# A two-layer graph network: row- and line-gathered edge sets interleaved, the MLP's tail moved by one set, and row gathers that add in SBUF

**Trace summary.** How to read it: one execution, slowest core, us unless ns; L and a number is a source line. 1 busy time by engine, 2 the same in 40 slices (tenths; PEclk the granted TensorE clock), 3 DMA queues, 4 the chain that set the end, 5 groups by cost and what they waited for, 6 DMA issues and landing times. The chain is left out here.

```text
span 3993.2 us, 84941 instructions
## 1 busy us (share of the span) xinstructions
PE 3152.1 (79%) x27502; PEld 3034.0 (76%) x27502; DVE 2479.3 (62%) x4954; ACT 1388.7 (35%) x4243; POOL 2008.8 (50%) x1845
## 2 busy tenths in 40 slices
PE   0388888888888877999968888989987677777775
PEld 0387888877887877888867888888887677777775
DVE  2488888888888876777753333555544355555554
ACT  0366666666666662222212222223221111111111
POOL 1266666666666651212247777777777632222320
PEclk9989888898888888999989999999998888888887
DMA  9942222222222227888856666666654344444441
GB/s 380 392 181 101 101 101 103 103 104 102 102 101 103 101 113 261 272 282 269 280 172 202 201 201 204 198 199 199 201 183 130 105 170 147 159 156 148 156 159 38
DMA packets 332452, 686.60 MB, mean 172 GB/s; under 512 B 40724, under 2 KB 119444, under 8 KB 332374
## 3 DMA queue, kind: packets, MB, share of 16 engines
q1 hardware_dynamic: 166696, 342.29, 24.9%
q0 software_dynamic: 84352, 245.17, 18.4%
q10 hardware_dynamic: 81326, 98.18, 7.0%
HBM read 388.30 MB, written 297.18 MB: 172 GB/s over the span
## 5 line engine op out<-in xcount | busy, mean ns | idle before, releaser
L1478 POOL DMA_INDIRECT r_rows<-x_rows,r_index x896 | 847.6, 946 | 291.9 <-issue 271.4
L798 PE MATMUL a_ps_rows<-a_window,a_at_hot 128*128 128x128 f32 x3808 | 605.6, 309 | 187.7 <-DVE a_at_hot L1011 183.7
L1537 PE MATMUL r_ps_sum<-r_hot,r_attr 128*128 128x128 f32 x3332 | 525.0, 320 | 247.9 <-DVE r_hot L1700 247.9
L1537 PEld LDWEIGHTS r_ps_sum<-r_hot,r_attr 128*128 128x128 f32 x3332 | 495.3, 234 | 259.2 <-issue 259.2
L798 PEld LDWEIGHTS a_ps_rows<-a_window,a_at_hot 128*128 128x128 f32 x3808 | 531.8, 216 | 209.6 <-issue 158.0
L725 POOL DMA_INDIRECT lines<-a_rows,a_target x476 | 506.3, 1064 | 330.7 <-ACT a_rows L890 269.8
L890 ACT ACTIVATE a_rows<-a_ps_rows,a_weight 128x128 f32<-128x128 f32 x1904 | 545.0, 371 | 301.0 <-PE a_ps_rows L798 296.8
L1172 PE MATMUL b_ps_ax<-b_hot,b_part 128*128 128x128 f32 x3920 | 463.4, 278 | 44.9 <-DVE b_hot L1232 44.8
L1172 PEld LDWEIGHTS b_ps_ax<-b_hot,b_part 128*128 128x128 f32 x3920 | 447.5, 193 | 56.5 <-DVE b_hot L1232 30.0
L1474 POOL DMA_INDIRECT r_rows<-x_lines,r_index x220 | 208.5, 948 | 521.9 <-DVE r_index L1713 467.1
L1721 DVE TENSOR_SCALAR r_at_hot<-r_ps_at,r_node_of 128x512 f32<-128x512 f32 x295 | 221.1, 749 | 342.6 <-PE r_ps_at L1498 320.5
(11 more groups left out here) (174 smaller groups left out, 5020.1 us busy)
## 6 DMA issues: line engine op xcount, KB each, us to landing
b_part<-lines SPq DMA_DIRECT2D x98, 1320.0 KB, 7.5
r_attr<-edge_attr_dram SPq DMA_DIRECT2D x118, 896.0 KB
x_lines<-r_stage SPq DMA_DIRECT2D x98, 768.0 KB
x_lines<-empty_line ACTq DMA_DIRECT2D x2, 25088.0 KB
lines<-empty_line ACTq DMA_DIRECT2D x6, 4224.0 KB, 31.3
r_rows<-x_rows,r_index POOLq DMA_INDIRECT x896
a_window<-x_dram SPq DMA_DIRECT2D x119, 64.0 KB, 1.8
lines<-a_rows,a_target POOLq DMA_INDIRECT x476
```

The source lines that it names most:

```text
L798: done = pe.matmul(ps_rows[g % 2][:, r * P:(r + 1) * P], at_hot[:, g, r * P:(r + 1) * P], window[:, q, :], start=True, stop=True)
L1478: pool.indirect_dma_start(rows[:, q, t, :], None, x1_rows, bass.IndirectOffsetOnAxis(index[:, q, t:t + 1], 0)).then_inc(rows_gathered[q], 16)
L1537: done = pe.matmul(ps_sum[u][:, 0:P], attr[:, u, t * P:(t + 1) * P], hot[:, u, t, :], start=t == 0, stop=False)
```

**Old kernel.**

| what | before |
|---|---|
| time, median of 3 runs | 3995.55 us (3993.74 to 3997.75) |
| the profiled execution's own time | 3994.97 us |
| its span | 3993.2 us |
| TensorE busy | 3152.1 us (79%) |
| VectorE busy | 2479.3 us (62%) |
| GpSimd busy | 2008.8 us (50%) |
| ScalarE busy | 1388.7 us (35%) |

**Task.**

```python
# layer 0
ax = segment_sum(edge_weight[:, None] * x[src], dst)
x = layernorm(x + ax @ W + b)
# layer 1
u = segment_sum(x[src], dst) + segment_sum(edge_attr_128, dst)
h = relu(u @ W1 + b1) @ W2 + b2 + x
h = normed(h) * gamma + beta
x = layernorm(x + h)
```

**Patch.** Layer 1 still has 64 row-gathered and 55 line-gathered sets, but in another order. Steps 0 to 51 are row sets; steps 52 to 99 are twelve rounds of one row set and three line sets; steps 100 to 118 are line sets. The host hands the index arrays to the kernel with the 64 row sets first (`order`), and `place_of` tells where a step's indices stand.

In a row set the indirect DMAs no longer fill a tile of their own: each adds its rows onto the edge attributes in SBUF (`compute_op=ALU.add`), after these have been loaded, so that the 14 products with the gathered rows go away and the 14 products with the attributes wait for the gathers. The attribute tiles get four buffers in place of two and are loaded four sets ahead.

VectorE's tail of a bucket (`first_part`, `second_part`, `third_part`) and ScalarE's roots move from the step of that bucket's output products into the next step. The one-hot matrix of lines is made one step ahead. The line indices are bounded once in place of once per set, and ScalarE writes them for both kinds of set.

The clear of the low part of the line table goes from two DMAs of ScalarE's queue at the start of layer 0 to one DMA per bucket on SyncE's queue, spread over the sets of layer 0.

```diff
 DIRECT = 64
+ALONE = 52
+MIX = 4
+ALL = ALONE + MIX * (DIRECT - ALONE)
...
+    def order(self):
+
+        alone = list(range(ALONE)) + list(range(ALONE, ALL, MIX))
+        return alone + [n for n in range(ALONE, ALL) if n % MIX] + list(range(ALL, self.sets))
...
+            def clear(b):
+                to = x1_lines[bass.ds(b * ROOM, FROM * P), :].rearrange("(p k) c -> p k c", p=P)
+                sp.dma_start(to, sorting.empty[:, 0:RUN * P].unsqueeze(1).to_broadcast([P, FROM, RUN * P])).then_inc(low_lines_cleared, 16)
+
+            def one(n, q, clears):
                 if has(n + TURNS):
                     sp.wait_ge(rows_summed, n * LISTS + 2 * LISTS)
                     passed(sp, kept)
                     load(n + TURNS, q)
+                if clears:
+                    clear(n)
             for m in range(TURNS):
                 load(m, m)
-            with sp.Fori(0, (s.sets - TURNS) // TURNS) as j:
+            cleared = B // TURNS
+            with sp.Fori(0, cleared) as j:
                 for q in range(TURNS):
-                    one(j * TURNS + q, q)
+                    one(j * TURNS + q, q, True)
+            with sp.Fori(cleared, (s.sets - TURNS) // TURNS) as j:
+                for q in range(TURNS):
+                    one(j * TURNS + q, q, False)
             for n in range((s.sets - TURNS) // TURNS * TURNS, s.sets):
-                one(n, n % TURNS)
+                one(n, n % TURNS, False)
+            for b in range(cleared * TURNS, B):
+                clear(b)
+            sp.wait_ge(low_lines_cleared, 16 * B)
...
             act.sem_inc(rows_ready, 2 * RUN)
-            for first in range(0, FROM * P, P):
-                to = x1_lines[0:B * ROOM, :].rearrange("(b k) c -> k b c", k=ROOM)
-                act.dma_start(to[first:first + P, :, :], sorting.empty[:, 0:RUN * P].unsqueeze(1).to_broadcast([P, B, RUN * P]))\
-                    .then_inc(bare_lines_set, 16)
-
...
-        attr = sb("r_attr", [P, 2, TILES * P])
+        attr = sb("r_attr", [P, 4, TILES * P])
...
+        def place_of(step):
+
+            n, q, j, region = step
+            if isinstance(n, int):
+                at = s.order().index(n)
+                return at, at >= DIRECT
+            if region < ALONE or region >= ALL:
+                return n, region >= ALL
+            if q == 0:
+                return j + (ALONE - ALONE // MIX), False
+            return j * (MIX - 1) + (q - 1 + DIRECT - ALONE // MIX * (MIX - 1)), True
...
-                rounds(engine, 0, s.lag, False, False, True)
-                rounds(engine, s.lag, full, False, True, True)
-                single(full, full + 4, False, True, True)
-                rounds(engine, full + 4, DIRECT - 4, False, True, False)
-                single(DIRECT - 4, DIRECT, False, True, False)
-                yield
-                rounds(engine, DIRECT, (s.sets - 1) // 4 * 4, True, True, False)
-                single((s.sets - 1) // 4 * 4, s.sets, True, True, False)
+                rounds(engine, 0, s.lag, False, True)
+                single(s.lag, s.lag + 4, True)
+                rounds(engine, s.lag + 4, full, True, True)
+                single(full, ALONE + 4, True)
+                rounds(engine, ALONE + 4, ALL - 4, True, False)
+                single(ALL - 4, ALL, False)
+                rounds(engine, ALL, s.sets // 4 * 4 - 4, True, False)
+                single(s.sets // 4 * 4 - 4, s.sets, False)
...
-            def one(n, q, j, lines, mlp, made):
-                if has(n + 2):
-                    sp.wait_ge(attr_used, n + 1)
+            def one(step, mlp, late, made):
+                n, q = step[0:2]
+                if has(n + 4):
+                    sp.wait_ge(used, n + 5)
                     passed(sp, kept)
-                    load_attr(n + 2, q % 2)
+                    load_attr(n + 4, q)
...
-            def one(n, q, j, lines, mlp, made):
-                if lines:
-                    pool.wait_ge(line_index_ready, n - (DIRECT - 1))
-                else:
-                    pool.wait_ge(index_ready, n + 1)
+            def one(step, mlp, late, made):
+                n, q = step[0:2]
+                if isinstance(n, int) and n == ALONE + 1:
+                    for u in range(2):
+                        pool.wait_ge(lines_stored[u], 16 + 16 * ((s.buckets + 2 - u) // 2))
+                    pool.wait_ge(bare_stored, 16)
+                pool.wait_ge(index_ready, n + 1)
                 passed(pool, kept)
                 pool.wait_ge(used, n + 1)
                 passed(pool, kept)
-                if lines:
+                if place_of(step)[1]:
                     for g in range(LISTS):
                         pool.indirect_dma_start(rows[:, q, g * RUN:(g + 1) * RUN, :].rearrange("p r f -> p (r f)"), None, x1_lines,
                                                 bass.IndirectOffsetOnAxis(index[:, q, g:g + 1], 0)).then_inc(rows_gathered[q], 16)
                 else:
+                    pool.wait_ge(attr_loaded[q], step[2] * 16 + 16)
+                    passed(pool, kept)
                     for t in range(TILES):
-                        pool.indirect_dma_start(rows[:, q, t, :], None, x1_rows,
-                                                bass.IndirectOffsetOnAxis(index[:, q, t:t + 1], 0)).then_inc(rows_gathered[q], 16)
-            for _ in steps(one)(pool):
-                for u in range(2):
-                    pool.wait_ge(lines_stored[u], 16 + 16 * ((s.buckets + 2 - u) // 2))
-                pool.wait_ge(bare_stored, 16)
+                        pool.indirect_dma_start(attr[:, q, t * P:(t + 1) * P], None, x1_rows,
+                                                bass.IndirectOffsetOnAxis(index[:, q, t:t + 1], 0),
+                                                compute_op=ALU.add).then_inc(rows_gathered[q], 16)
+            steps(one)(pool)
...
             def output(i):
                 pe.wait_ge(relu_ready, i * J + J)
+                if not isinstance(i, int) or i > 0:
+
+                    pe.wait_ge(val_ready[0], i)
                 for h in range(J):
                     pe.matmul(ps_out[:, 0:P], hid[:, h, :], kept.w2[:, h, :], start=h == 0, stop=False)
                 pe.matmul(ps_out[:, 0:P], kept.ones[0:1, :], kept.b2[:], start=False, stop=True).then_inc(mlp_ready, 1)
 
-            def attrs(n, q, j, low, high):
+            def attrs(step, low, high):
+                n, q, j = step[0:3]
                 u = q % 2
+                lines = place_of(step)[1]
                 if low == 0:
-                    pe.wait_ge(attr_loaded[u], j * 32 + (q // 2 * 16 + 16))
+                    pe.wait_ge(attr_loaded[q], j * 16 + 16)
 
                     pe.wait_ge(sums_added, n + 1)
                     pe.wait_ge(hot_ready, n + 1)
+                    if not lines:
+                        pe.wait_ge(rows_gathered[q], landed(step))
                 for t in range(low, high):
-                    done = pe.matmul(ps_sum[u][:, 0:P], attr[:, u, t * P:(t + 1) * P], hot[:, u, t, :], start=t == 0, stop=False)
-                if high == TILES:
-                    done.then_inc(attr_used, 1)
-
-            def others(n, q, j, lines, low, high):
+                    done = pe.matmul(ps_sum[u][:, 0:P], attr[:, q, t * P:(t + 1) * P], hot[:, u, t, :],
+                                     start=t == 0, stop=not lines and t == TILES - 1)
+                if high == TILES and not lines:
+                    done.then_inc(used, 1)
+
+            def others(step, low, high):
+                n, q = step[0:2]
                 u = q % 2
-                count = SLOTS if lines else TILES
+                at, lines = place_of(step)
+                if not lines:
+                    return
                 if low == 0:
-                    if lines:
-                        pe.wait_ge(slot_hot_ready, n - (DIRECT - 1))
-                        pe.wait_ge(rows_gathered[q], j * (16 * LISTS) + (DIRECT // 4 * 16 * (TILES - LISTS) + 16 * LISTS))
-                    else:
-                        pe.wait_ge(rows_gathered[q], j * (16 * TILES) + 16 * TILES)
-                for t in range(low, min(high, count)):
-                    done = pe.matmul(ps_sum[u][:, 0:P], rows[:, q, t, :], (slot_hot if lines else hot)[:, u, t, :],
-                                     start=False, stop=t == count - 1)
-                if high >= count:
+                    pe.wait_ge(slot_hot_ready, at - (DIRECT - 1))
+                    pe.wait_ge(rows_gathered[q], landed(step))
+                for t in range(low, high):
+                    done = pe.matmul(ps_sum[u][:, 0:P], rows[:, q, t, :], slot_hot[:, u, t, :],
+                                     start=False, stop=t == SLOTS - 1)
+                if high == SLOTS:
                     done.then_inc(used, 1)
...
                 def make(at):
                     if at < len(todo):
                         line_nodes(*todo[at])
-                if lines:
```

(153 more changed lines are left out.)

21 lines of the change are left out of this document (6 added, 15 removed).

**Outcome.** The edit cost 2.6% of the run time.

The change is slower: 4101.06 us median (4099.36 to 4106.17, 4 runs) against 3996.65 us of the kernel before (the median of four runs on the same chip), a ratio of 1.0262 with a 95% interval of 1.0245 to 1.028. The forecast was 3670 us, range 3590 to 3780.

What follows compares the result with a forecast made beforehand. GpSimd's gather issue bounds row sets; TensorE, waiting for VectorE's one-hot half behind the MLP's tail, paces line sets. Start -64, lone row sets 0, mixed rounds -226, last line sets -59, allowance +25: together -324, giving 3670 us (3590 to 3780).

Steps and rivals of the forecast that it cites:

- the 52 row sets that stay alone: Row sets outside the mixed rounds: 17.5 us each if an adding gather costs GpSimd what a plain one does, change 0.
- this way to a slower end: Adding gathers in the 52 sets: GpSimd's 0.946 us doubled, 690 us lost, time about 4330 us; slower given 0.05.
- the row products: TensorE's products with gathered rows: the 201.5 us removed are mostly off the path, as TensorE has room during row gathers.
- The start: ScalarE's queue spends 64.54 us issuing two line-table clears while other engines wait; moving them to SyncE gives about -64 us.
- The mixed rounds: Twelve rounds of one row and three line sets: 58.4 us falls to 39.5 (GpSimd needs 32.5), -226 us.
- The line sets at the end: Last 19 line sets, where TensorE waited 2.92 us behind the MLP's tail: 3.1 us less each, -59 us.
- The allowance of 25 us: Added for the 52 row sets: products all wait for the gather, no row product fills gaps between line parts.

**Why the prediction was wrong.**

**The main cause.** An indirect DMA of 128 rows that adds onto its destination holds GpSimd for 1.542 us where a plain one holds it for 0.946 us. The kernel has 896 of them, and GpSimd's issue is what bounds a row set, so 896 x 0.596 = 534 us more work lie nearly all on the path. With `compute_op` alone left out (the edge attributes of the row sets are then not summed) the kernel took 3588.89 us, 512 us less than the change's 4101.06. With everything of the change but the adding gathers, and the attribute loads released as early as before, it took 3583.27 us, 0.8971 of the time before (0.8956 to 0.8986).

**The step that failed.** The prediction put the 52 row sets that stay alone at 17.5 us, "if an adding gather costs GpSimd what a plain one does: 0". No row of the trace before showed an adding gather, and the sum took the plain one's price for it. The trace after shows 25.8 us for a set: the first 53 (the 52 and the one that opens the first mixed round) took 1369.9 us in place of 928. The same plain price stood in the mixed rounds, where GpSimd was put at 32.5 us and needed 40.9. The prediction named this way to a slower end, with a doubled price and 4330 us (its own sum gives 3670 + 690 = 4360 us, before the mixed rounds lose anything), but gave a slower time a chance of 0.05. The true rise, 63%, was enough, because it falls on the engine that never rests in this stage. By an estimate from the same numbers, with every gather on the path, a rise of about half would have eaten all of the 412 us that the rest gains (412 / 896 = 0.46 us on 0.946 us).

**What the row products were worth.** The prediction said that taking them away is mostly off the path, since TensorE has room while GpSimd issues row gathers. That held: with plain gathers the kernel with the products (3583.27 us) and the one without products and without the add (3588.89 us) are level, and their first 53 row sets take 926.6 and 926.2 us. The change bought room on TensorE, which had some (791.9 us busy of 928 before), with time of GpSimd, which had none. In the mixed rounds TensorE had no room either (busy for all of 390 us with the products, 365.55 without), but the round stayed at 35.2 and 35.4 us: without the products it waits for VectorE instead, 21.7 us in that stretch.

**The start.** Forecast -64 us for moving the clear off ScalarE's queue. ScalarE's first work came 64 us earlier, the first product of layer 0's message sums (`a_ps_rows`) 58 us earlier (170.5 to 112.0 us), but the first row gather of layer 1 only 39 us earlier. Of the 19 us lost after that first product, 6 went in the message sums (1318.7 us from the first to the last of these products, then 1324.8), and 16 between the last product of the bucket norm (`b_ps_ax`) and the first gather (14.7 us, then 30.5), while the bucket norm itself took 3 us less. The 16 have a cause in the trace: ScalarE's first index now waits for VectorE to bound the line indices (23.39 us idle before it), which stands behind the 10.5 us clear of `ut`. What lengthens the message sums by 6 us is open.

**The mixed rounds.** Forecast 39.5 us for a round of one row set and three line sets; with the adding gathers it took 42.0 us, nearly all of it GpSimd's work (40.9 us), and with plain ones and own products 35.2 us, bound by TensorE. The estimate of 10.5 us for a line set on TensorE was too high: it takes 9.1 us once nothing holds it up.

**The line sets at the end.** Forecast 3.1 us less each; measured 4.5 us (13.63 to 9.10). The mechanism that the prediction named fits the trace: VectorE's tail no longer stands between TensorE's output products and the next one-hot half, and the wait of 2.92 us before the 18 attribute products is gone. The size was off because these products were slow as well: they took 3.62 us behind the wait and take 2.17 us now, at a granted clock of 1.00 in place of 0.87 over the stage. The wait and the slowness together are 4.4 of the 4.5 us. The Trainium skill, page "TensorE: Matmul & The Clock Gate", section "Part 1: The HAM clock gate (the "warmup" mystery)", says that the granted clock follows how busy the engine has lately been; the two stretches agree, 0.87 with waits and 1.00 without.

**The allowance of 25 us** for the row sets, where all products wait for the gathers and the line parts lose their fillers, was not needed: with plain gathers into the attribute tile, every product still behind them, the first 53 row sets took 926.2 us, as before (928 us). What TensorE lost in gaps fitted into the time that GpSimd takes anyway.

**Put together:** without the adding gathers the other parts give 412 us (3995.74 to 3583.27) where 324 were forecast, and the add takes back 518 us. In the trace of that kernel the first row gather comes 44 us earlier (64 forecast), the twelve rounds gain 12 x 23.2 = 278 us (226), the last 19 line sets 19 x 4.5 = 86 us (59), and the row sets lose nothing (25). So even with the price of the gather right, the sum was some 90 us short, and 3583.27 us lies just under its range of 3590 to 3780. How the gain splits between the moves is an estimate, since no run undoes the later tail alone, and the one-hot matrix of lines moved with it: 4.5 us on each of 55 line sets are about 250 us. The interleaving, tried with 4 rounds in place of 12 in kernels whose row sets were slower (20.2 us, see below), gave 6.5 us a round.

**A step in the experiments that failed too.** A first kernel that put back the row sets' own tile and own products, and kept the rest of the change, took 3740.76 us, some 140 us above what the theory said, with 20.2 us for a row set. Its attribute loads waited for the last product of a set on SyncE's queue, and the rows for the line parts, which stand behind them in that queue, came late (159.7 us of TensorE's waits). With the wait put on the attribute products alone, the kernel took 3583.27 us and the 140 us were gone. In the change's own row sets this does not appear, since there the attribute products are a set's last.

**What stays open:** what GpSimd does in the added 0.6 us. The trace shows 143 packets for an adding gather against 32, so it may be that it writes more descriptors, but no run here separates that. That the price falls on each adding gather, and is not the queue filling up behind many of them, is shown: with every second gather adding, the plain ones in between took 0.98 us and the kernel 3861.86 us, 239 us of the 512 back, and in the change the first adding gather, after 38.67 us in which GpSimd issued nothing, took 1.60 us.

**What to carry to other kernels.**

Before work is moved from one engine to another, look which of the two never rests in that stage: here 14 products went from an engine with room to one whose issue set the pace. An instruction form that no row of the profile shows has no known price, so run it once by itself, or give the case that it is dearer a real chance, above all where hundreds of it stand on the path. When one part of a change is undone to price it, see whether a semaphore that others wait on has moved with it.

**What the runs showed of the hardware.**

- An indirect gather of 128 rows of 512 bytes held GpSimd for 0.944 to 0.946 us, and 1.542 us when it adds in SBUF; the gap to the next was 0.30 us either way. A gather of 128 lines of 2 KB held it for 0.946 us as well, so for the plain form a row four times as long made no difference; no run here varies the number of rows.
- The adding form moved its rows in 143 recorded packets a gather against 32, and took twice the time of the DMA engines (0.545 us of all 16 against 0.269).
- The Trainium skill, page "DMA: Bandwidth & Descriptors", section "Anatomy of one DMA — SWDGE (gpsimd) path", lists descriptor generation as a small, variable part of the fixed time of one DMA, and says that many descriptors can be emitted before the cost shows. No run here separates that part from the rest of GpSimd's time for a gather. As a whole, that time is not small in a stream of gathers: 0.946 us and 1.542 us apiece set the pace of the row sets, about a quarter of the span before (928 us for the first 53) and a third after (1370 us).
